# A macaron block on one core: order of stack transfers and projections, ten packed score steps a unit, and token work placed behind the last unit's scores

### What is the reference?

```python
x = x + 0.5 * ffn(layernorm(x))
x = x + attn(layernorm(x))
x = x + 0.5 * ffn(layernorm(x))

def ffn(x):                       # hidden 1024, fwht: Walsh-Hadamard transform over it
    return fwht(silu(x @ W1.T) * (x @ W3.T)) @ W2.T

def attn(x):
    k, q, v = split(x @ Wqkv + bqkv)
    scores = einsum('bsnh,btnh->bnst', k, q) / sqrt(16)
    scores = triu(scores) + -10000 * tril(ones, k=-1)
    p = softmax(scores, axis=2)
    return einsum('bnkq,bknh->bqnh', p, v) @ Wo + bo
```

### Which lines change?

There are three groups of edits. In the middle, the transfers of the stacks and of the parts are issued in another order, GpSimd makes the inverse deviations after one third part and sets two buffers later, and each late projection stands ahead of two suffix sums, no longer between them. In the units, the two steps of a chunk with 384 and 128 columns become one step of 512 columns with two masks, so that a unit has 10 steps, not 12; the ring items get new places and two steps are scored ahead, not three. In the last unit, the transposes and projections of chunk 0 stand behind the scores of their step and ahead of the values, the gate of the second hidden block is made at the unit's end, and a small Silu is called ahead of the last copy of the outputs.

```diff
-STEPS = [(c, j, max(0, j * P - c * CH)) for c in range(2) for j in range(KT) if j * P < (c + 1) * CH]
+def packed_steps():
+    steps = []
+    for c in range(2):
+        j0 = c * TPC
+        steps += [(c, ((j, 0, 0),)) for j in range(j0 + 1)]
+        steps += [(c, ((j0 + 1, P, 0), (j0 + 3, 3 * P, 3 * P))), (c, ((j0 + 2, 2 * P, 0),))]
+    return steps
+STEPS = packed_steps()
...
-AHEAD = 3
+AHEAD = 2
+PLACE_OF = (0, 1, 2, 0, 1, 2, 0, 1, 2, 1)
+USED_BEFORE = (3, 2, 2, 3, 3, 3, 3, 3, 3, 2)
...
-RED_PLACES = ((3, 0, 1), (1, 2, 1), (1, 2, 0), (2, 1, 2), (2, 1, 2), (0, 3, 1),
-              (0, 2, 1), (0, 2, 1), (0, 2, 0), (2, 2, 0), (1, 0, 0), (0, 0, 0))
-OTHERS = {(2, 2): [("ot", 0, 0, 0)], (4, 2): [("mt", 0, 0, 0)], (10, 1): [("ot", 1, 0, 0)], (11, 1): [("mt", 1, 0, 0)]}
+RED_PLACES = ((2, 1, 3), (1, 1, 2), (0, 3, 2), (1, 2, 2), (0, 2, 2), (1, 1, 2), (1, 3, 1), (2, 1, 1), (1, 0, 0), (0, 0, 0))
+OTHERS = {(3, 0): [("ot", 0, 0, 0)], (6, 0): [("mt", 0, 0, 0)], (9, 1): [("mt", 1, 0, 0)], (9, 2): [("ot", 1, 0, 0)]}
...
-RINGS_LATE = {12: (20, 21, 24), 13: (24, 25, 28), 14: (28, 29, 32), 15: (32, 33, 35)}
-RINGS_SCORES = ((35, 37), (37, 39), (39, 39))
+RINGS_LATE = {12: (20, 22, 24), 13: (24, 26, 28), 14: (28, 30, 32), 15: (32, 35, 38)}
+RINGS_SCORES = ((38, 39), (39, 39))
... (SyncE)
-            for k in range(4):
+            for k in range(3):
                 send_parts(k)
...
             landed(0)
             load_stack(0, 0, 0, 0)
+            send_parts(3)
             send_parts(4)
             landed(2)
             load_stack(1, 0, 0, 0)
-            send_parts(5)
-            send_parts(6)
+            for k in range(5, 8):
+                send_parts(k)
             landed(4)
             load_stack(0, 0, 0, 1)
-            send_parts(7)
             landed(6)
             load_stack(1, 0, 0, 1)
-            send_parts(8)
-            send_parts(9)
-            load_stack(0, 1, 1, 0)
-            send_parts(10)
-            load_stack(1, 1, 1, 0)
-            send_parts(11)
+            for k in range(8, LATE):
+                send_parts(k)
+            for which in range(2):
+                load_stack(which, 1, 1, 0)
... (TensorE, the middle)
                 a, b, end = RINGS_LATE[k]
+                project(k)
                 if k == LATE:
                     pe.wait_ge(v_done, NVAL)
                 suffix_sums(2 * (k - LATE))
-                first_rings(a, a + 1)
-                project(k)
-                first_rings(a + 1, b + 1)
+                first_rings(a, b)
                 suffix_sums(2 * (k - LATE) + 1)
-                first_rings(b + 1, end)
+                first_rings(b, end)
... (TensorE, a unit's scores and values)
-                    last = nc.tensor.matmul(ps_s[p][:, hh, 0:CH - q0], ks[:, par, j // TPC, h, (j % TPC) * P:(j % TPC + 1) * P],
-                                            qs[:, par, c, h, q0:CH], start=True, stop=True)
+                    for j, q0, at in tiles:
+                        last = nc.tensor.matmul(ps_s[p][:, hh, at:at + CH - q0],
+                                                ks[:, par, j // TPC, h, (j % TPC) * P:(j % TPC + 1) * P],
+                                                qs[:, par, c, h, q0:CH], start=at == 0, stop=True, skip_group_check=True)
...
-                for h in range(GH):
-                    last = nc.tensor.matmul(ps_o[VW * h:VW * (h + 1), q0:CH], vg[:, par, j, h, :],
-                                            probs[:, s % RING, h, 0:CH - q0], start=j == 0,
+                for j, q0, at in tiles:
+                    for h in range(GH):
+                        last = nc.tensor.matmul(ps_o[VW * h:VW * (h + 1), q0:CH], vg[:, par, j, h, :],
+                                                probs[:, PLACE_OF[s], h, at:at + CH - q0], start=j == 0,
... (TensorE, the last unit: these three calls stood ahead of the step's scores)
                         else:
+                            if last and t == AT_SLOT:
+                                pe.wait_ge(ring_free, ring0)
+                                att_transposes(0)
+                            if last and t == WO_SLOT:
+                                output_projection(0, FREE_BANKS)
+                            if last and t == OUT_SLOT:
+                                norm_transposes("OUT", 0, FREE_BANKS)
...
-                    ring_item(("ot", 1, 0, 0), 1, ring0 + pos, unit, par, unit)
+                    ring_item(("ot", 1, 0, 0), LAST_PLACE, ring0 + pos, unit, par, unit)
+                    up(NC * NH + 1, 0, 1, (0,))
... (ScalarE, the middle and the last unit)
             for m in range(4):
+                first_part(LATE + m)
                 suffix_out(2 * m)
                 if m in (1, 2):
                     value_hi(2 * m + 2)
-                first_part(LATE + m)
...
                 if last:
+                    nc.scalar.activation(silu_table[:], neg_half[:], ACT.Silu)
                     copy_o(unit, 1)
... (GpSimd)
-                tile = probs[:, s % RING, :, 0:P]
-                nc.gpsimd.affine_select(out=tile, in_=tile, compare_op=ALU.is_ge, fill=0.0, base=0,
-                                        pattern=[[0, GH], [1, P]], channel_multiplier=-1).then_inc(p_masked, 1)
+                for at in [at for m, at in MASKS if m == s]:
+                    tile = probs[:, PLACE_OF[s], :, at:at + P]
+                    nc.gpsimd.affine_select(out=tile, in_=tile, compare_op=ALU.is_ge, fill=0.0, base=0,
+                                            pattern=[[0, GH], [1, P]], channel_multiplier=-1).then_inc(p_masked, 1)
...
             third_part(0)
-            third_part(1)
             inverse_deviation("FF", NC - 1)
-            third_part(2)
-            third_part(3)
-            pool.wait_ge(down_done, NC)
-            nc.gpsimd.memset(vg[:], 1.0).then_inc(vg_ones, 1)
-
-            nc.gpsimd.memset(num[:], 0.0).then_inc(o_done, 1)
-            for k in range(4, LATE):
+            for k in range(1, LATE):
                 third_part(k)
+                if k == 5:
+                    pool.wait_ge(down_done, NC)
+                    nc.gpsimd.memset(vg[:], 1.0).then_inc(vg_ones, 1)
+                if k == 6:
+                    nc.gpsimd.memset(num[:], 0.0).then_inc(o_done, 1)
```

More of the change, by code:

```diff
@@ L65 @@
 WSPLIT = 4
-STEPS = [(c, j, max(0, j * P - c * CH)) for c in range(2) for j in range(KT) if j * P < (c + 1) * CH]
+def packed_steps():
[6 more added lines that the diff above has]
+STEPS = packed_steps()
+WIDTHS = [sum(CH - q0 for j, q0, at in tiles) for c, tiles in STEPS]
 NSTEP = len(STEPS)
@@ L71 @@
 SLOT_BASE = 2000
-AHEAD = 3
-DIAG = [s for s, (c, j, q0) in enumerate(STEPS) if j * P >= c * CH]
+AHEAD = 2
+MASKS = [(s, at) for s, (c, tiles) in enumerate(STEPS) for j, q0, at in tiles if j * P >= c * CH]
+DIAG = sorted({s for s, at in MASKS})
+PLACE_OF = (0, 1, 2, 0, 1, 2, 0, 1, 2, 1)
+USED_BEFORE = (3, 2, 2, 3, 3, 3, 3, 3, 3, 2)
 def red_width(i, piece):
@@ L217, in macaron @@
         exp_table = sb("exp_table", [P, TPC], F32)
+        silu_table = sb("silu_table", [P, TPC], F32)
         mp = sb("mp", [P, 3 * MA], F32)
@@ L304, in chunk_of @@
             return t[:, bass.ds(c * TPC, TPC), :]
+        LAST_PLACE = 3
         AT_SLOT, WO_SLOT, OUT_SLOT, UP_SLOT = 0, 2, 5, 7
@@ L543, in feed_forward @@
                 for hc in range(NH):
-                    if hc > 0 or not (isinstance(c, int) and (layer, c) == (1, 0)):
+                    if not (isinstance(c, int) and (layer, c) == (1, 0) and hc < 2):
                         up(k0 + hc, c, hc)
+                    elif hc == 1:
+                        pe.wait_ge(ring_free, RING_TOTAL)
+                        up(k0 + hc, c, hc, (1,))
                     if hc == 0:
@@ L721, in ring_item @@
                 kind, a, h, piece = item
-                out = ps_ring[bank]
+                out = banks[bank]
                 if free_at is not None:
@@ L747, in scores @@
             def scores(step, s, p, par, unit):
-                c, j, q0 = STEPS[s]
+                c, tiles = STEPS[s]
                 if p == 0 and s in (0, STEPS_C0):
@@ L755, in scores @@
                     h = 2 * p + hh
-                    last = nc.tensor.matmul(ps_s[p][:, hh, 0:CH - q0], ks[:, par, j // TPC, h, (j % TPC) * P:(j % TPC + 1) * P],
-                                            qs[:, par, c, h, q0:CH], start=True, stop=True)
+                    for j, q0, at in tiles:
+                        last = nc.tensor.matmul(ps_s[p][:, hh, at:at + CH - q0],
+                                                ks[:, par, j // TPC, h, (j % TPC) * P:(j % TPC + 1) * P],
+                                                qs[:, par, c, h, q0:CH], start=at == 0, stop=True, skip_group_check=True)
                 last.then_inc(s_ps, 1)
             def values(step, s, par, unit):
-                c, j, q0 = STEPS[s]
+                c, tiles = STEPS[s]
                 pe.wait_ge(p_done, step * 2 + 2)
                 if s in DIAG:
```

(34 more changed lines are left out.)

### What did one profiled run look like?

How to read it: one execution, slowest core, us unless ns; L and a number is a source line. 1 busy time by engine, 2 the same in 40 slices (tenths; PEclk the granted TensorE clock), 3 DMA queues, 4 the chain that set the end, 5 groups by cost and what they waited for, 6 DMA issues and landing times.

```text
span 608.8 us, 11645 instructions
## 1 busy us (share of the span) xinstructions
PE 590.6 (97%) x3888; PEld 403.5 (66%) x3888; DVE 407.2 (67%) x797; ACT 287.7 (47%) x441; POOL 144.7 (24%) x231
## 2 busy tenths in 40 slices
PE   7999999999989999999999999999999999999997
PEld 4888988888876643434343434344538889898886
DVE  5866666664679678888888888888653653645433
ACT  3443333323453666666666666665574332333322
POOL 1036100000355652424242424242420100100000
PEclk7999999999999999999999999999999999999999
DMA  7400000000278241312020202120000000000000
GB/s 280 175 2 1 1 0 0 1 1 1 53 200 215 54 112 48 79 29 79 27 78 27 78 27 78 27 54 1 2 1 1 2 31 4 2 34 0 32 3 36
DMA packets 21778, 28.53 MB, mean 47 GB/s; under 512 B 4208, under 2 KB 17264, under 8 KB 21616
## 3 DMA queue, kind: packets, MB, share of 16 engines
q1 hardware_dynamic: 21744, 28.08, 15.8%
HBM read 19.48 MB, written 8.39 MB: 46 GB/s over the span
## 4 chain that ended last, share of the span: by engine, by line
PE 85%; DVE 4%; ACT 3%; issue 2%; DMA 2%; POOL 2%; SPq 1%; POOLq 0%; ACTq 0%; DVEq 0%
PE bank L516 29%; PE pair L531 14%; PE bank L771 11%; PE pair L756 10%; PE bank L729 9%; ACT probs L1079 2%; DVE mp L1391 2%; PE bank L735 2%; PE pair L474 2%; PE pair L684 2%; PE pair L502 1%; PE bank L744 1%; DMA w_raw<-in_w1t 1%; POOL stage L1582 1%; PE bank L598 1%
## 5 line engine op out<-in xcount | busy, mean ns | idle before, releaser
L1391 DVE TENSOR_REDUCE mp<-bank 128x1 f32<-128x512 f32 (+3 forms) x304 | 183.6, 656 | 28.8 <-PE bank L735 19.2
L516 PE MATMUL bank<-xt,w 128*128 (+1 forms) x756 | 184.9, 394 | 0.6 <-DVE num L1416 0.6
L1079 ACT ACTIVATE probs<-pair 128x1024 f32<-128x1024 f32 (+1 forms) x192 | 146.0, 811 | 74.6 <-PE pair L756 74.5
L516 PEld LDWEIGHTS bank<-xt,w 128*128 128x128 f32 x756 | 138.1, 189 | 27.8 <-issue 0.9
L531 PE MATMUL pair<-w,uh 128*128 128x256 f32 x504 | 100.8, 284 | 0.8 <-DVE ul L1233 0.8
L729 PE MATMUL bank<-ks,qs 96*128 96x512 bf16 (+3 forms) x384 | 99.0, 328 | 2.6 <-DMA ks<-parts 1.9
L756 PE MATMUL pair<-qs,ks 99*128 99x512 bf16 (+3 forms) x384 | 87.4, 327 | 2.4 <-ACT probs L1079 1.6
L1228 DVE TENSOR_TENSOR u<-u,bank 128x512 f32<-128x512 f32 x63 | 43.1, 684 | 68.9 <-PE bank L516 65.4
L939 ACT CAST uh<-u 128x512 fp32r<-128x512 f32 x63 | 39.1, 620 | 104.6 <-DVE u L1228 92.1
L531 PEld LDWEIGHTS pair<-w,uh 128*128 128x128 f32 x504 | 82.6, 191 | 3.9 <-DVE ul L1233 1.4
L771 PE MATMUL bank<-probs,vg 128*32 128x512 f32 (+3 forms) x768 | 81.8, 498 | 0.3 <-ACT probs L1079 0.3
(11 more groups left out here) (139 smaller groups left out, 514.7 us busy)
## 6 DMA issues: line engine op xcount, KB each, us to landing
parts<-stage SPq DMA_DIRECT2D x32, 192.0 KB, 2.8
qs<-parts SPq DMA_DIRECT2D x16, 192.0 KB, 2.8
qs<-parts SPq DMA_DIRECT2D x48, 64.0 KB, 2.6
ks<-parts SPq DMA_DIRECT2D x16, 192.0 KB, 3.0
ks<-parts SPq DMA_DIRECT2D x48, 64.0 KB, 2.7
x<-in_x SPq DMA_DIRECT2D x3, 512.0 KB, 10.1
out_tokens<-x SPq DMA_DIRECT2D x3, 512.0 KB, 2.6
w_raw<-in_w2t SPq DMA_DIRECT2D x1, 1024.0 KB, 8.4
```

The source lines that it names most:

```text
L516: last = nc.tensor.matmul(ps[hc % 2][:], w[:, wp, d, hc * P:(hc + 1) * P], xt[:, bass.ds(c, 1), xp, d, :].rearrange("p o t -> p (o t)"), s ...
L1079: nc.scalar.activation(probs[:, s % RING, 2 * p:2 * p + 2, 0:CH - q0], ps_s[p][:, :, 0:CH - q0], ACT.Exp, scale=SCALE).then_inc(p_done, 1)
L1391: nc.vector.reduce_max(mp[:, at:at + heads], src[:, 0:heads * n].rearrange("p (h n) -> p h n", n=n), AX.X).then_inc(ring_free, 1)
```

### How fast was the old version?

| | |
|---|---|
| median of 3 runs | 608.4 us (608.27 to 609.12) |
| the profiled execution: its own time, its span | 610.32 us, 608.8 us |
| PE (TensorE matmuls) busy | 590.6 us (97%) x3888 |
| DVE (VectorE) busy | 407.2 us (67%) x797 |
| ACT (ScalarE) busy | 287.7 us (47%) x441 |
| POOL (GpSimd) busy | 144.7 us (24%) x231 |
| chain that ended last, share by engine | PE 85%; DVE 4%; ACT 3% |

### What did the forecast say?

TensorE was taken to bound the kernel in all three places; 1.0 us in the middle, 2.2 us in the units and 1.3 us in the last unit sum to 4.5 us, so 608.4 becomes 603.9 us, range 600.5 to 608.0 us.

### Faster or slower?

New time over old: 0.9871, so faster.

The changed kernel takes 600.86 us (600.29 to 601.59, 4 runs) against 608.76 us for the kernel before (608.27 to 609.32, 4 runs). The ratio is 0.9871 with a 95% interval of 0.9853 to 0.9888, so the change wins 7.9 us. The time lies inside the range of 600.5 to 608.0 us, near its lower end; the gain is 1.76 times the 4.5 us that were forecast.

The account below looks back on a forecast made before the run.

Parts of the forecast that it names:

- The step that TensorE bounds all three places: Middle, units and last unit: TensorE bounds all, its columns stay the same, only idle time and blocks' fixed cost can be won.
- The units, forecast at 2.2 us less: Eight units: packed steps save at most 3.2 us of fixed block costs; less new waits, 2.2 us in all.
- The term for the block of values: Units: a block of values costs about 0.20 us whatever its width; packing removes two such parts in each of eight units.
- 0.1 us of new waits on each unit: Units: fewer matmuls ahead of the transpose of the maxima, and two masks to wait for, cost 0.1 us a unit.
- The middle, forecast at 1.0 us less: Middle: earlier inverse deviation and first stack loaded sooner take some of the first 2.5 us idle; 1.0 us less.
- the projection ahead counts for little: Middle: the projection moved ahead covers one suffix-sum copy of two, as it already did before; little counted.
- The last unit, forecast at 1.3 us less: Last unit: two waits of 0.51 and 0.60 us shrink or fill, exponentials start sooner; 1.3 us less.
- The step on the gate of the second block: Last unit: the gate of the second block fills the 0.60 us wait ahead of the first full up projection.
- The step on the work moved behind scores: Last unit: the 0.51 us wait ahead of the output projection shrinks behind scores.
- The feared 0.9 us of waits in each of seven units: Units: transpose of maxima and two masks make TensorE wait 0.9 us more each, giving about 610 us; slower had chance 0.16.

### Why the direction was right and three sizes were off

**Main cause.** The gain comes above all from the units, where TensorE runs ten blocks of values in place of twelve and no longer waits for the maxima. Five whole units took 148.18 us after the change and 151.94 us before. With the values of each packed step taken in two blocks again and everything else as changed, they took 150.61 us: 2.43 of the 3.76 us came back, by 0.24 us for each of ten blocks, with the idle time the same. The window of the kernel before:

```profile
257.25:409.19 151.94, 149.91 (x1172) 63.77 (x1170) 129.06 (x260) 96.47 (x136) 49.64 (x101) 1.00 0.18 50
```

The groups of TensorE's instructions over those five units say the same, before and then after (busy us, mean ns, idle us ahead of it):

```profile
L756 PE MATMUL pair<-qs,ks 99*128 99x512 bf16 (+3 forms) x240 | 55.0, 327 | 0.8 <-ACT probs L1079 0.7
L771 PE MATMUL bank<-probs,vg 128*32 128x512 f32 (+3 forms) x480 | 51.1, 498 | 0.0
...
L739 PE MATMUL bank<-ident_b,mpart 128*48 128x128 bf16 x10 | 2.3, 227 | 1.2 <-issue 1.2
```

```profile
L777 PE MATMUL pair<-qs,ks 99*128 99x512 bf16 (+2 forms) x240 | 53.9, 326 | 1.0 <-ACT probs L1099 1.0
L794 PE MATMUL bank<-probs,vg 128*32 128x512 f32 (+3 forms) x480 | 49.1, 496 | 0.5
...
L759 PE MATMUL bank<-ident_b,mpart 128*48 128x128 bf16 x10 | 2.3, 227 | 0.0
```

Values fell by 2.0 us, scores by 1.1 us, and idle time by 0.5 us, since the wait ahead of the transpose of the maxima (1.2 us) went and 0.7 us came elsewhere. These are the same 240 score and 480 value matmuls. With the values in two blocks again, the values took 51.1 us as before the change and the scores stayed at 54.0 us: the 2.0 us are shown to be the number of blocks, while no run takes apart why the scores fell.

**What bounds the kernel.** The step that TensorE bounds all three places and can only win idle time and fixed costs of blocks held: the columns are the same, VectorE's and ScalarE's busy times hardly moved (407.2 to 404.8 and 287.7 to 286.4 us), and from the first projection of queries to the second feed-forward pass TensorE won 5.37 us of busy and 3.55 us of idle time.

**The units, forecast at 2.2 us less.** The forecast took at most 16 fixed costs of 0.20 us, 3.2 us in all, less 0.1 us of new waits a unit; this makes 2.4 us and not 2.2. The term for the block of values was right and a little small: 0.20 us was read from widths of 512 and 128 columns, 0.24 us was measured by splitting blocks. The Trainium skill, in TensorEngine Tiling (Array Packing), section Tiling Modes, says that changing the tiling mode, not just the tile, drains TensorE. The values are 128*32 matmuls among 128*128 and 96*128 ones, and 0.24 us a block agrees with a drain at each visit; no run here separates the drain from the change of data type at the same places. Two steps failed. The forecast put 0.1 us of new waits on each unit, for the transpose of the maxima and the two masks, but idle time fell by 0.1 us a unit (2.03 to 1.54 us over five), and the wait ahead of the transpose of the maxima went from 1.2 us over the five to none. And it counted nothing for the scores, which take 0.2 us less a unit. A unit became 0.75 us shorter, not 0.3 us.

**What the packing needed.** The steps' packing alone, on the kernel before, won only 2.9 us of the time, though its units were as short as the changed kernel's: with two steps scored ahead, TensorE waited 1.92 us for the first unit's maxima. The forecast had no such wait at the entry of the units; in the changed kernel three more of the matmul groups that make these maxima (ring items) stand ahead of the first scores, and the wait is not there. On top of the new transfers, packing and the middle's new order together are worth 6.1 us: with all of the change but the token work, the stretch from the first projection of queries to the second feed-forward pass was 295.21 us, with the transfers alone 301.35 us. Of that, the late projection ahead of its suffix sums is 0.8 us, as the run with it put back between them showed.

**The middle, forecast at 1.0 us less.** The direction was right, the size of the first part was off: it was guessed as a part of 2.5 us idle, and the trace held the number. TensorE waited 1.90 us for the first key stack, and this was all of the idle time from the first projection to the first maxima (22.54 less 20.64 us). In the kernel before:

```profile
179.52 0.38 PE L729 MATMUL bank<-ks,qs 96*128 96x128 bf16 x4 [1.90 <-DMA ks<-parts]
```

With the transfers and GpSimd's order alone the kernel took 606.60 us against 608.93 us, and the stretch had no idle time left. SyncE's order alone changed nothing that the times show (608.91 us against 609.15 us): GpSimd still made the part that the key loads follow after 2.1 us of memory sets, the loads went out 17.8 us behind the first projection, and TensorE waited 1.76 us. With GpSimd's order changed too they went out 15.7 us behind it and TensorE did not wait. How much of this the earlier inverse deviation gave, which the forecast named, and how much the later memory sets, no run separates. The Trainium skill, in DMA: Bandwidth & Descriptors, section Anatomy of one DMA — SWDGE (gpsimd) path, says that a wait on a semaphore happens on the issuing sequencer and not in the DMA engines. The trace agrees for the transfers that SyncE issues here: with its order alone changed, the loads of the key stack went out at 173.59 us, right behind the sends that end at 173.55 us and wait for GpSimd's part.

The forecast that the projection ahead counts for little because it covers one suffix copy of two either way held as to the copies (0.84 us of waits against 1.00 us). It missed what else the order does: with the projection back between the suffix sums TensorE waited another 0.65 us for VectorE on the first unit's maxima.

**The last unit, forecast at 1.3 us less.** This was too large: the two waits that it named, 0.51 us ahead of the output projection and 0.60 us ahead of the first full up projection, are 1.11 us together, and the token work is worth 0.6 us. The step on the gate of the second block held: it fills the wait of 0.60 us, and from the last copy of outputs to that projection it takes 1.15 us where the same kernel with the old token order and without the early Silu takes 1.99 us. The step on the work moved behind scores failed. With the old order the ten-step kernel no longer had the 0.51 us ahead of the output projection and had a wait of 0.61 us before the transposes of outputs instead; in the new order waits of 0.16 and 0.31 us stand there. From the seventh unit's first copy of outputs to the last copy the new order takes 49.11 us and the old one 48.97 us, so the move won nothing.

**The sum.** Forecast: 1.0, 2.2 and 1.3 us, 4.5 in all. Measured between the first projection of queries and the second feed-forward pass: 2.2 us by the transfers, 0.8 us by the projection ahead, 5.3 us (6.1 less 0.8) by the packed steps with the maxima in their new places, 0.6 us by the token work, 8.9 in all. So the total lay inside the range although the units' term was less than half of what the packed steps brought and the last unit's was twice too large. The whole times say 7.9 us. Where the other 1.0 us went is not shown; outside that stretch single executions scatter by as much (the first projection of queries alone began between 154.7 and 157.0 us). The feared 0.9 us of waits in each of seven units did not come: over five units idle time was 1.54 us in all.

### What carries over to other kernels?

An engine at 97% busy can still hide several us: count how often its matmuls change between kinds, measure one block by two widths, and put blocks of one kind together before hunting for idle time. A wait for a transfer is priced by its own line (1.90 us here), and its cause may be neither the queue nor the transfer but other tasks of another engine ahead of the data. When steps become fewer, look at what else used the old steps as cover; packing alone waited 1.92 us at the entry of the units. And compare two traces between events inside the changed part: 2.9 of the 8.3 us that the busy time fell by lay outside it.

### What did the runs show of the hardware that was not expected?

A block of 128*32 values between other matmuls cost 0.24 us beyond its columns at a granted clock of 1.00 (2.4 GHz), shown as busy time and not as a wait; about 0.20 us of it stood in the rows of the values (51.1 against 49.1 us for ten blocks), the rest in those of the maxima between the blocks (62.5 against 61.9 us).

Parts that no edit touched varied from execution to execution. The first projection began between 154.7 and 157.0 us in eight traces. The granted clock goes with it in part: its mean from 9 to 16 us was 0.53 and 0.54 in the two traces that began at 157.0 us, 0.76 to 0.81 in the three that began between 155.3 and 156.1 us, and 1.00 in those that began at 154.7, 154.9 and 155.8 us. In the trace with 0.53 it was 0.50 (1.2 GHz) from 9.3 to 15.2 us, and TensorE had been idle since 7.2 us when it fell.

The part from the first full up projection to the end was 148.2 to 148.6 us in seven of the traces and 150.3 us in that of the changed kernel, with TensorE's work in it the same. The 2.0 us lie behind the issue of the last output transfer: from there to the end it took 4.6 us in that trace and 2.6 to 2.7 us in the others. Why that transfer took longer once stays open.
